# A post-norm block on one core: operands of one difference in four exchanged, layer norms applied by VectorE out of PSUM, MLP scales folded into the weights

**Trace summary.** The page is one execution under the profiler, slowest core; times in us unless marked ns, Lnnn a source line. Parts: engine busy times, 40 slices in busy tenths (PEclk is TensorE's granted clock), DMA queues, the critical chain, the costliest instruction groups (busy, mean ns, idle before and its releaser), DMA issues.

```text
span 2661.5 us, 49821 instructions
## 1 busy us (share of the span) xinstructions
PE 2189.1 (82%) x20428; PEld 854.9 (32%) x20428; DVE 1784.4 (67%) x2170; ACT 2082.6 (78%) x1492; POOL 2204.0 (83%) x664
## 2 busy tenths in 40 slices
PE   5657767887979889797988979788898978889887
PEld 1012223342423324242332424333242333324443
DVE  6587868676685866768576685867668586766321
ACT  5879998878878887887878788887978888797211
POOL 7999999879798897989989798897979889797001
PEclk8788989998999999898999989999998999989899
DMA  3001313040311304032130402214040230404230
GB/s 128 1 8 43 75 40 73 17 90 10 80 38 40 73 19 90 12 64 53 40 73 13 96 13 56 61 24 86 7 97 20 46 71 16 89 8 96 47 74 8
DMA packets 426201, 132.77 MB, mean 50 GB/s; under 512 B 400512, under 2 KB 418048, under 8 KB 425472
## 3 DMA queue, kind: packets, MB, share of 16 engines
q1 hardware_dynamic: 425984, 129.61, 22.9%
HBM read 82.92 MB, written 42.47 MB: 47 GB/s over the span
## 4 chain that ended last, share of the span: by engine, by line
PE 51%; DVE 17%; POOL 15%; issue 8%; ACT 7%; DMA 1%; SPq 0%; DVEq 0%; ACTq 0%; POOLq 0%
PE W L1023 16%; POOL zp L502 14%; PE LB L928 10%; PE LD L928 8%; DVE zv L600 7%; PE W L963 4%; ACT zp L785 3%; ACT zv L785 2%; PE W L1035 2%; PE W L987 2%; DVE logit L658 2%; PE W L1010 2%; PE W L952 2%; DVE t L674 2%; PE PD L885 1%
## 5 line engine op out<-in xcount | busy, mean ns | idle before, releaser
L502 POOL TENSOR_TENSOR zp<-dsub,pair 128x2048 f32<-128x2048 f32 (+1 forms) x512 | 2096.6, 4135 | 170.8 <-PE LD L928 111.7
L600 DVE SCALAR_TENSOR_TENSOR zv<-pair,relR,PA 128x992 f32<-128x992 f32 (+7 forms) x1008 | 1177.8, 1216 | 227.8 <-PE LB L928 227.2
L785 ACT ACTIVATE zp<-zp 128x1856 f32<-128x1856 f32 (+8 forms) x512 | 915.1, 1787 | 171.7 <-POOL zp L502 161.6
L785 ACT ACTIVATE zv<-zv 128x1856 f32<-128x1856 f32 (+8 forms) x512 | 911.3, 1783 | 0.0
L928 PE MATMUL LD<-zp,ctr 128*32 128x496 f32 (+7 forms) x4032 | 566.9, 627 | 222.1 <-ACT zp L785 173.2
L928 PE MATMUL LB<-zv,ctr 128*32 128x496 f32 (+7 forms) x4032 | 545.9, 606 | 74.4 <-ACT zv L785 62.4
L1023 PE MATMUL W<-hid,h1t 128*128 128x512 f32 x512 | 252.1, 635 | 8.7 <-DVE hid L700 8.7
L928 PEld LDWEIGHTS LD<-zp,ctr 128*32 128x32 f32 x4032 | 97.3, 112 | 475.0 <-ACT zp L785 312.7
L1023 PE MATMUL W<-hid,h2t 128*128 128x512 f32 x512 | 238.5, 606 | 1.7 <-ACT hid L825 1.7
L928 PEld LDWEIGHTS LB<-zv,ctr 128*32 128x32 f32 x4032 | 98.7, 110 | 427.6 <-issue 193.4
L626 DVE SCALAR_TENSOR_TENSOR logit<-th,LB 128x512 f32<-128x512 f32 x128 | 87.9, 686 | 183.6 <-PE LB L928 183.6
(11 more groups left out here) (107 smaller groups left out, 1617.1 us busy)
## 6 DMA issues: line engine op xcount, KB each, us to landing
band<-band_scratch SPq DMA_DIRECT2D x128, 512.0 KB, 5.7
band_scratch<-ev SPq DMA_DIRECT2D x64, 512.0 KB, 4.0
band_scratch<-logit SPq DMA_DIRECT2D x4, 1152.0 KB, 10.4
xTp<-in_xT SPq DMA_DIRECT2D x16, 256.0 KB, 4.0
xTv<-gmax SPq DMA_DIRECT2D x256, 16.0 KB
xTv<-in_xT SPq DMA_DIRECT2D x16, 256.0 KB, 2.6
res<-in_x SPq DMA_DIRECT2D x16, 256.0 KB, 5.8
out<-res SPq DMA_DIRECT2D x16, 256.0 KB, 2.3
```

What stands on the lines that cost most here:

```text
L502: pool.tensor_tensor(o, now, later, ALU.subtract).then_inc(zp_ready, 1)
L600: ins = dve.scalar_tensor_tensor(out=z[:, i, :, 0:w], in0=pair_at(par, BOND, lag, [[T, 2], [1, w]]), scalar=relR[:, 63 - lag:64 - lag], in ...
L785: act.activation(z, z, ACT.Gelu, bias=0.0).then_inc(g_ready, 1)
```

**Old kernel.**

- median time, us: 2667.26 (2664.85 to 2667.62)
- profiled execution, us: 2663.25
- its span, us: 2661.5
- busy: TensorE: 2189.1 us, 82%
- busy: GpSimd: 2204.0 us, 83%
- busy: ScalarE: 2082.6 us, 78%
- busy: VectorE: 1784.4 us, 67%
- chain that ended last: PE 51%, DVE 17%, POOL 15%, issue 8%, ACT 7%

**Task.**

```python
disp = (x @ W_disp)                                   # 16 heads of 16
strain = disp_win - disp[:, :, :, None, :]            # 64 lags
bond_act = gelu(strain @ W_strain + rel_emb @ W_pos)
damage_act = gelu(strain @ W_dmg + b_dmg)
damage = sigmoid((damage_act @ W_dmg_out)[..., 0] + b_dmg_out[0])
logits = (bond_act @ W_bond)[..., 0] - 10.0 * damage
out = einsum('bntd,bntde->bnte', softmax(masked logits), val_win) @ W_cproj
x = layernorm(x + out)
h = silu((x @ w1.T) * s1) * ((x @ w2.T) * s2)
h = gelu((h @ h1.T) * sh1)
h = gelu((h @ h2.T) * sh2)
x = layernorm(x + (h @ w3.T) * s3)
```

**Modification.** Five things are done. For chunks with v = 3 the difference on GpSimd is taken with its operands exchanged, and ScalarE's GELU undoes the sign by a scale of -1. Both residuals are added in place in PSUM, the statistics are read from there, and VectorE applies each norm with four operations of 128 x 128 that subtract the mean and multiply by the inverse deviation; GpSimd keeps the addition of epsilon and the power. The output projection goes to the bank PD, three slots later, and y has two buffers. The MLP's scales are multiplied into the weights once, at the second iteration. One tile, rows, holds the input rows of the first residual and then the output of the second norm.

```diff
-    "cproj": V2 + 4,
+    "cproj": V2 + 7,
...
-    "normalise": [V2 + 1, V2 + 5], "residual": V2 + 8,
+    "normalise": [V2 + 1, V2 + 5], "residual": V2 + 11, "norm1": V2 + 14,
+    ... "mlp_residual": V4 + 0, "norm2": V4 + 3,
-POOL_AT = {"rstd1": V2 + 13, "norm1": V3 + 0, "rstd2": V4 + 4, "norm2": V4 + 4}
+POOL_AT = {"rstd1": V2 + 12, "rstd2": V4 + 1}
...
-        W = [pb(f"W{i}") for i in range(3)]
+        W = [pb(f"W{i}") for i in range(3)] + [PD]          # "cproj": bank 2 -> 3
...
+                if exists(it, 2):
+                    wait(sp, out_done, v["stored_rows"])
+                    sp.dma_start(rows[:, :, :], x_rows(x, v["row"])).then_inc(xr_in, 16)
...
-                    pool.tensor_tensor(o, now, later, ALU.subtract).then_inc(zp_ready, 1)
+                    first_in, second_in = (later, now) if v == 3 else (now, later)
+                    pool.tensor_tensor(o, first_in, second_in, ALU.subtract).then_inc(zp_ready, 1)
...
-                    pool.tensor_tensor(rows[:, :, :], rows[:, :, :], stats[:, :, 0:1].to_broadcast([P, TT, C]),
-                                       ALU.subtract).then_inc(step_done, 1)
...
-                    wait(pool, res2_ready, b)
-                    pool.tensor_tensor(y[:, :, :], res[:, :, :], rstd[:, :].unsqueeze(2).to_broadcast([P, TT, C]),
-                                       ALU.mult).then_inc(y_ready, 1)
...
-                    pool.tensor_tensor(res2[:, :, :], res2[:, :, :], rstd2[:, :].unsqueeze(2).to_broadcast([P, TT, C]),
-                                       ALU.mult).then_inc(out_ready, 1)
...
+                def normed(dst, bank, stats, inverse):
+                    for a in range(TT):
+                        ins = dve.tensor_scalar(dst[:, a, :], bank[:, P * a:P * a + P], stats[:, a, 0:1],
+                                                inverse[:, a:a + 1], ALU.subtract, ALU.mult)
+                    return ins
...
+                def first_norm(b, buf):
+                    dve.wait_ge(rstd_ready, b + 1)
+                    wait(dve, res2_ready, b - 1)
+                    normed(y[buf], W[BANK["cproj"]], mv, rstd).then_inc(w_free[BANK["cproj"]], 1)
...
+                def mlp_residual(b, buf):
                     ready(b, "mlpout")
+                    w = W[BANK["mlpout"]]
+                    dve.tensor_tensor(w[:, :], w[:, :], y[buf][:, :, :].rearrange("p a c -> p (a c)"),
+                                      ALU.add).then_inc(res2_ready, 1)
...
-                    dve.tensor_tensor(res2[:, :, :], src, w3sb[:, :].unsqueeze(1).to_broadcast([P, TT, C]),
-                                      ALU.mult).then_inc(w_free[BANK["mlpout"]], 1)
...
+                def second_norm(b):
+                    dve.wait_ge(rstd2_ready, b + 1)
                     wait(dve, out_done, 16 * b)
+                    normed(rows, W[BANK["mlpout"]], mv2, rstd2).then_inc(w_free[BANK["mlpout"]], 1)
...
+                    for wt, i in ((w1t, 0), (w2t, 1)):
+                        dve.tensor_tensor(wt[:, :], wt[:, :], hid1[:, i, :], ALU.mult).then_inc(scales_made, 1)
+                    for wt, i in ((h1t, 2), (h2t, 3)):
+                        dve.tensor_tensor(wt[:, :, :], wt[:, :, :], hid1[:, i, :].unsqueeze(1).to_broadcast([P, KB, DH]),
+                                          ALU.mult).then_inc(scales_made, 1)
...
-                    act.activation(z, z, ACT.Gelu, bias=0.0).then_inc(g_ready, 1)
+                    sign = -1.0 if kind == DMG and c % 4 == 3 else 1.0
+                    act.activation(z, z, ACT.Gelu, bias=0.0, scale=sign).then_inc(g_ready, 1)
...
                 def output_projection(b):
                     pe.wait_ge(w_free[BANK["heads1"]], bank_use(b, "heads1") + 1)
+                    pe.wait_ge(gmax_ready, min(b + 2, BATCHES) if isinstance(b, int) else b + 2)
```

More of the change, by code:

```diff
@@ L77 @@
 PE_ATT = {
-    "cproj": V2 + 4, "maxT": V1 + 7, "maxTT": V1 + 8, "maxB": V1 + 10, "val0": V1 + 15, "ev0a": V1 + 17,
+    "cproj": V2 + 7, "maxT": V1 + 7, "maxTT": V1 + 8, "maxB": V1 + 10, "val0": V1 + 15, "ev0a": V1 + 17,
     "ev0b": V1 + 18, "ev1a": V1 + 18, "ev1b": V1 + 19, "ev2a": V1 + 20, "ev2b": V1 + 22, "ev3a": V1 + 23,
@@ L100 @@
     "evict_a": [V1 + 20, V1 + 21, V1 + 23, V1 + 26], "evict_b": [V1 + 21, V1 + 22, V1 + 25, V1 + 29],
-    "normalise": [V2 + 1, V2 + 5], "residual": V2 + 8,
-    "gate": [V3 + 6, V3 + 7, V3 + 11, V3 + 14], "mlp_residual": V4 + 0, "copy_a": [0, 0],
+    "normalise": [V2 + 1, V2 + 5], "residual": V2 + 11, "norm1": V2 + 14,
+    "gate": [V3 + 6, V3 + 7, V3 + 11, V3 + 14], "mlp_residual": V4 + 0, "norm2": V4 + 3, "copy_a": [0, 0],
     "copy_d": [-STEP + 28, -STEP + 32],
 }
-POOL_AT = {"rstd1": V2 + 13, "norm1": V3 + 0, "rstd2": V4 + 4, "norm2": V4 + 4}
+POOL_AT = {"rstd1": V2 + 12, "rstd2": V4 + 1}
 PE_ORDER, PE_STAGE = {}, {}
@@ L169, in block_kernel @@
         gcol = sb("gcol", [P, 2])
-        w3sb = sb("w3sb", [P, P])
         xTp = sb("xTp", [P, T])
@@ L177, in block_kernel @@
         yT = hid2[:, KB - 1, :]
-        y = sb("y", [P, TT, C])
-        res = sb("res", [P, TT, C])
-        res2 = sb("res2", [P, TT, C])
+        y = [sb(f"y{i}", [P, TT, C]) for i in range(2)]
+        rows = sb("rows", [P, TT, C])
         gmax = sb("gmax", [P, 8 + T + 8])
@@ L199, in block_kernel @@
         boraw = sb("boraw", [P, 1])
[L200 to L205, removed]
         m8 = sb("m8", [P, HH])
@@ L248, in block_kernel @@
         res2_ready = sem("res2_ready")
+        res_ready = sem("res_ready")
         rs_step = sem("rs_step")
@@ L251, in block_kernel @@
         rstd_ready = sem("rstd_ready")
-        y_ready = sem("y_ready")
         tanh_gate = sem("tanh_gate")
@@ L256, in block_kernel @@
         rstd2_ready = sem("rstd2_ready")
-        out_ready = sem("out_ready")
         out_done = sem("out_done")
         recip_done = sem("recip_done")
-        w_ready = [sem(f"w_ready{i}") for i in range(3)]
-        w_free = [sem(f"w_free{i}") for i in range(3)]
+        w_ready = [sem(f"w_ready{i}") for i in range(4)]
+        w_free = [sem(f"w_free{i}") for i in range(4)]
         block = ctx.enter_context(nc.Block())
@@ L338, in _ @@
             late(w3t[:, :, :], w3T.rearrange("(k p) o -> p k o", p=P))
-            for dst, src in ((s1, w1_s), (s2, w2_s), (sh1, h1_s), (sh2, h2_s)):
-                late(dst[:, :], src)
-            late(w3sb[:, :], w3_s.partition_broadcast(P))
+            for i, src in enumerate((w1_s, w2_s, h1_s, h2_s)):
+                late(hid1[:, i, :], src.partition_broadcast(P))
+            late(hid2[:, 0, 0:P], w3_s.partition_broadcast(P))
             sp.wait_ge(dve_const, DVE_ZERO)
@@ L383, in store_output @@
             def store_output(v):
-                sp.wait_ge(out_ready, v["normed2"])
-                sp.dma_start(x_rows(out, v["out_row"]), res2[:, :, :]).then_inc(out_done, 16)
+                sp.wait_ge(w_free[BANK["mlpout"]], v["normed2"])
+                sp.dma_start(x_rows(out, v["out_row"]), rows[:, :, :]).then_inc(out_done, 16)
             def body(it, par):
-                store_stage, store_early = POOL_AT["norm2"] // STEP, POOL_AT["norm2"] % STEP < 14
+                store_stage, store_early = DVE_AT["norm2"] // STEP, DVE_AT["norm2"] % STEP < 14
                 att, store, nxt = exists(it, 1), exists(it, store_stage), exists(it, -1)
@@ L401, in body @@
                     v["batch"] = fixed(b + 1)
-                    v["normed"] = fixed(b)
                     v["multiplied"] = fixed(NB * b)
@@ L407, in body @@
                     v["block"] = [fixed(NB * b + k - 1) for k in range(NB)]
-                    this_cols, this_row = fixed(b * T), fixed(b)
+                    this_cols = fixed(b * T)
+                if exists(it, 2):
+                    v["stored_rows"] = fixed(16 * (it - store_stage + 1))
+                    v["row"] = fixed(it - 2)
                 if store:
-                    v["normed2"] = fixed(it - store_stage + 1)
+                    v["normed2"] = fixed(bank_use(it - store_stage, "mlpout") + 1)
                     v["out_row"] = fixed(it - store_stage)
@@ L440, in body @@
                         store_output(v)
-                    wait(sp, y_ready, v["normed"])
-                    sp.dma_start(res[:, :, :], x_rows(x, this_row)).then_inc(xr_in, 16)
             iterations(sp, body)
@@ L501, in differences, with inverse_deviation @@
                     o = zp[:, c % ZP_RING, 2 * T * first:].rearrange("p (i f t) -> p i f t", f=2, t=T)
-                    pool.tensor_tensor(o, now, later, ALU.subtract).then_inc(zp_ready, 1)
-                def inverse_deviation(b, var, stats, rows, shifted_var, step_done, result, done):
+                    first_in, second_in = (later, now) if v == 3 else (now, later)
+                    pool.tensor_tensor(o, first_in, second_in, ALU.subtract).then_inc(zp_ready, 1)
+                def inverse_deviation(b, var, stats, shifted_var, step_done, result, done):
                     pool.wait_ge(var, 4 * (b + 1))
```

(89 more changed lines are left out.)

**Effect.** Run time went up by 0.65%.

| | before | after |
|---|---|---|
| median, us | 2666.78 (2664.85 to 2667.62) | 2683.11 (2681.26 to 2687.88) |
| ratio, 95% interval | | 1.0065, 1.0048 to 1.0082 |
| span of the profiled execution, us | 2661.5 | 2680.1 |
| GpSimd busy, us | 2204.0 | 2042.5 |
| VectorE busy, us | 1784.4 | 1814.9 |

The kernel became 0.65% slower, although GpSimd does 161.5 us less. TensorE runs the same 20428 matmuls, yet is busy 23.3 us longer, at a lower granted clock.

The account below looks back on a forecast made before the run. GpSimd was taken to bound each iteration's first phase; savings of about 10 us there, half counted, gave 5.4 us an iteration, 87 us over 16. Forecast: 2580 us, between 2535 and 2635 us, with chance 0.88 of over 0.2% faster.

Parts of the forecast that it names:

- the pace of the first phase: First some 85 us of each 157.2 us iteration: GpSimd runs without idle time, so its savings there lie on the path.
- a difference has two lengths: GpSimd's chunk differences: about 4.55 us for v = 0 and 3, 3.78 us for v = 1 and 2.
- 3.9 us of the exchange: GpSimd, first phase: exchanged operands save 0.77 us on each of five v = 3 chunks, 3.9 us there.
- four norm operations: Norm work leaving GpSimd: four operations of 1.04 us an iteration.
- 2 us of the wait: GpSimd's 7.08 us wait ahead of y goes; only 2 us counted, as the second norm's power awaits the same residual.
- The sum itself: GpSimd ends the first phase about 10 us earlier; half counted as gain, 5.4 us an iteration, 87 us over 16.
- the wait ahead of the first norm: GpSimd's wait of 7.08 us ahead of y, which was to go.
- VectorE takes about 1 us more: VectorE gains eight small operations and loses one large one, about 1 us more, in slots where it is busy.
- the second phase stays: Later part of an iteration, where TensorE fills the chain and GpSimd waits for it: no change expected.
- The way named to the other side: Second norm holds its PSUM bank until slot 3; TensorE and rings wait 2 us longer each iteration: 2700 us; slower 0.07.

**Why the prediction was wrong.**

The prediction had the kernel 87 us faster, 5.4 us an iteration, because GpSimd has less to do; it became 16 us slower. Two of its steps failed. It took GpSimd to set the pace of the first phase of an iteration, and in the loop GpSimd does not. And it counted VectorE's new operations by their length, about 1 us, and put the place where they stand in VectorE's order at nothing; that place cost 3.4 us an iteration.

The main cause of the slowdown, shown: the first norm's four VectorE operations were put in slot 14 ahead of the last gate product, which TensorE needs for the first hidden layer. TensorE then waits 1.6 to 1.9 us where it waited 0.25 us, its granted clock falls, and the layer's first eight matmuls take 5.17 or 6.46 us in place of 3.70 us. With these four operations moved behind that gate product, in the same slot and with nothing else altered, the kernel took 2634.7 us, 48.4 us less than the changed kernel's 2683.1 us and 1.2% less than before; moved four slots later it took 2636.6 us. Over the two kinds of iteration the wait accounts for (1.92 + 1.56) / 2 - 0.29 = 1.45 us and the longer matmuls for (6.46 + 5.17) / 2 - 3.70 = 2.1 us, together 3.6 us; with the order mended an iteration is 158.75 - 155.3 = 3.45 us shorter (the means of 157.7 and 159.8 us and of 154.2 and 156.4 us). The division between wait and clock is read from the traces; no run changed one without the other.

Point by point:

- That a difference has two lengths and that exchanging the operands brings v = 3 (chunks whose second operand is read 3 elements further) down to 3.78 us: right. It measured 3.82 us. GpSimd's busy time fell by 161.5 us, and with the exchange alone by 97.7 us.
- That GpSimd sets the pace of the first phase, so that 3.9 us of the exchange, four norm operations and 2 us of the wait lie on the path: this is the step that failed, and with it the whole gain. Having no idle time, and keeping ScalarE waiting for 10.6 us, was taken as being on the path. With the exchange undone in the changed kernel, iterations in the loop stayed at 159.8 and 157.7 us, the same to a tenth; with the exchange alone on the kernel before, the kernel took 2673.1 us, 0.2% longer: in its trace TensorE only comes sooner to a wait for a VectorE product, which grows from 3.71 to 4.25 us, and runs the matmuls behind it at a lower clock. The path of the loop in that phase runs through VectorE up to the last maximum (28.5 us behind the bond projection, TensorE's product that opens an iteration, before and 29.1 us after the change) and then through TensorE behind the gate products; that the four places of the ring give GpSimd this freedom is argued, no run changed the ring. Only the first three iterations, with little else to do, go by GpSimd: the exchange alone shortened them by 14.0 us together. The trace of the kernel before showed it already: GpSimd's 15% of the chain that ended last lie in these three iterations and in the last one, and the twelve between have none.
- The sum itself: 3.9 us, four operations of 1.04 us and 2 us make 10.1 us, and half of that is 5.0 us, not 5.4 us. Nothing hangs on it.
- That the wait ahead of the first norm would shrink: right in kind, since GpSimd waits 4.0 us there in place of 7.1 us, and worth nothing in the loop for the same reason.
- That VectorE takes about 1 us more: too little. The four operations of a norm take 1.36 us, so two norms less the dropped product of 0.69 us make 2.0 us. But the size was not what decided. Behind the gate product the 1.36 us of the first norm cost no more than they do four slots later, and ahead of it they cost 3.4 us an iteration: 158.75 us against 155.3 us.
- That the second phase stays: right. TensorE is busy 66.63 us in the last 68 us of an iteration both before and after, so any delay that reaches it stays a delay.
- The way named to the other side, a stall of TensorE at the first gate because the second norm holds its bank: the stall came, but not on the path. In every other iteration TensorE waits 2.3 us there for the second norm, and the first gate's two matmuls take 2.07 us in place of 1.12 us; yet they start 16.0 us after the bond projection, against 17.1 us before, and VectorE's last maximum comes at 29.1 us in both kinds of iteration. The kernel became slower in a way that the prediction did not name.

TensorE's timeline at that first gate, after the change:

```profile
1536.98 2.07 PE L1008 MATMUL W<-hid,w1t 128*128 128x512 f32 x2 [2.30 <-DVE rows L666]
```

With the order mended the kernel is 32 us faster than before, and its 2634.7 us lie just inside the range that was forecast (2535 to 2635 us). That is luck, since the gain was to come from GpSimd's pace in the loop. Of the 28.7 us by which the profiled execution is shorter, 6.7 us arise in the first three iterations, and 21.9 us, 1.8 us each, in the twelve behind them.

What the change did win in the loop, 2.3 us or more up to the max broadcast, is not the exchange, as the run without it shows. In the trace of before the output projection waits 1.39 us there for a bank that a gate holds, and then takes 2.07 us, 3.5 us together; after the change it has a bank of its own, stands three slots later and takes 1.2 us without that wait. The difference of 2.3 us fits, but the projection was not moved by itself, and the shorter activations of the MLP may have a part in it, so this remains argued.

**What to carry to other kernels.**

An engine that is busy without a gap and keeps another waiting need not set the pace: with a ring between them, follow the chain of waits through the phase, or make that engine faster alone, before counting its savings. An engine's share of the chain over the whole run can come from the filling of the pipeline alone, so look at it stage by stage. When work is moved to an engine with time to spare, its place in that engine's order matters more than its length: put it behind whatever the bottleneck engine is about to need. A wait of under 2 us ahead of TensorE's work can cost more than itself, because the granted clock may fall for the matmuls behind it.

**What the runs showed of the hardware.**

- The time of a GpSimd subtraction of two float32 operands of 2048 elements depended here on where its second operand starts and on the order of the two. With the second operand read from an offset that is a multiple of four elements it took 4.55 us, one or two elements further 3.8 us, three further 4.55 us, and three further with the operands exchanged 3.82 us.
- ScalarE's activations with a constant scale are shorter than those with a scale from a column: the GELU of 512 elements from PSUM took 684 ns before and 593 ns after, once the scales were in the weights, and the gate's tanh 676 ns and 594 ns. The Trainium skill, "ScalarE: Activation LUTs", section "What ACT_TABLE_LOAD costs", states that each operand given by a pointer adds about 93 ns; the 91 and 82 ns here agree.
